# The residual of a text layer as TensorE transposes of a float32 input, with the input's lower half made later by GpSimd

**Profiler page.** One profiled execution on the slowest core, in us unless ns is written; L12 is line 12 of the kernel. 1 busy time (PEld: TensorE's weight loads), 2 busy tenths in 40 slices (PEclk: granted clock), 3 DMA queues, 4 the chain that ended last, 5 costly groups with the idle time before them and its releaser, 6 DMA issues.

```text
span 1122.7 us, 20595 instructions
## 1 busy us (share of the span) xinstructions
PE 974.4 (87%) x5838; PEld 846.0 (75%) x5839; DVE 757.1 (67%) x1967; ACT 602.3 (54%) x1343; POOL 579.8 (52%) x630
## 2 busy tenths in 40 slices
PE   5878999999999999999898872499999999999910
PEld 3668999999999999998666752377777777777710
DVE  1666899999999998998677767244444444444448
ACT  1466776877788777666598853122322322322314
POOL 4523765567667766777617767222222222222336
PEclk8998999999999999999999975699999999999965
DMA  9451001000100000011168226123323322223264
GB/s 273 136 148 61 1 1 66 1 2 1 67 1 1 2 25 2 10 58 58 37 200 265 67 70 227 55 47 49 49 47 48 50 48 47 47 47 48 47 147 133
DMA packets 54751, 75.49 MB, mean 67 GB/s; under 512 B 9366, under 2 KB 46996, under 8 KB 52630
## 3 DMA queue, kind: packets, MB, share of 16 engines
q1 hardware_dynamic: 32926, 49.47, 14.3%
q0 software_dynamic: 16640, 18.53, 9.8%
q10 hardware_dynamic: 5112, 6.59, 2.1%
HBM read 45.38 MB, written 29.14 MB: 66 GB/s over the span
## 4 chain that ended last, share of the span: by engine, by line
PE 68%; POOL 10%; DVE 8%; DMA 4%; issue 4%; ACT 3%; SPq 2%; POOLq 0%; DVEq 0%; ACTq 0%
PE bank L1273 16%; PE bank L1589 10%; PE bank L1338 7%; PE bank L1566 6%; PE bank L1575 5%; PE bank L1574 4%; POOL xrows L1183 3%; PE bank L1333 3%; PE bank L1569 3%; PE bank L1581 2%; POOL xtok L1061 2%; DMA xtok<-in_tok_emb,tokens_s 2%; PE bank L1321 2%; SPq L541 1%; PE bank L1322 1%
## 5 line engine op out<-in xcount | busy, mean ns | idle before, releaser
L1212 POOL DMA_INDIRECT yrows<-arena_b,dest_i x64 | 99.3, 1551 | 267.6 <-ACT arena_b L1018 259.8
L1745 DVE SCALAR_TENSOR_TENSOR arena_b<-bank,sml,arena_b 128x304 f32<-128x304 f32 (+2 forms) x384 | 195.2, 522 | 20.9 <-ACT arena_b L787 18.1
L1273 PE MATMUL bank<-xt_hi,w_hi 128*128 128x308 f32 x512 | 160.0, 312 | 4.6 <-DVE arena_b L1745 3.2
L1273 PE MATMUL bank<-xt_hi,w_lo 128*128 128x308 f32 x512 | 157.3, 307 | 0.0
L1273 PE MATMUL bank<-xt_lo,w_hi 128*128 128x308 f32 x512 | 156.9, 306 | 0.0
L2066 DVE TENSOR_TENSOR arena_b<-bank,arena_b 128x512 f32<-128x512 f32 x64 | 44.2, 691 | 141.1 <-PE bank L1575 77.3
L1099 POOL TENSOR_TENSOR u_halves<-arena_b,u_halves 128x308 fp32r<-128x308 f32 x128 | 110.2, 868 | 29.8 <-ACT arena_b L799 29.7
L1093 POOL TENSOR_TENSOR y_lo<-arena_b,y_hi 128x308 fp32r<-128x308 f32 x128 | 108.1, 859 | 29.1 <-ACT y_hi L811 28.9
L1273 PEld LDWEIGHTS bank<-xt_hi,w_hi 128*128 128x128 f32 x512 | 98.0, 191 | 5.4 <-DVE arena_b L1745 3.5
L1589 PE MATMUL bank<-arena_b 128*128 x384 | 98.6, 393 | 1.1 <-DVE arena_b L2082 0.9
L1273 PEld LDWEIGHTS bank<-xt_hi,w_lo 128*128 128x128 f32 x512 | 98.0, 191 | 0.0
(11 more groups left out here) (212 smaller groups left out, 2650.8 us busy)
## 6 DMA issues: line engine op xcount, KB each, us to landing
arena_b<-xrows SPq DMA_DIRECT2D x64, 129.5 KB, 2.1
wg_raw<-in_w_gate SPq DMA_DIRECT2D x4, 1024.0 KB, 7.5
yrows<-arena_b SPq DMA_DIRECT2D x1, 3648.0 KB, 18.7
h_all<-seq SPq DMA_DIRECT2D x8, 448.0 KB
w_raw<-in_w_in SPq DMA_DIRECT2D x3, 1024.0 KB, 4.8
arena_b<-in_w_down SPq DMA_DIRECT2D x3, 1024.0 KB, 8.4
wu_raw<-in_w_up SPq DMA_DIRECT2D x2, 1024.0 KB, 7.8
wu_s<-in_w_up SPq DMA_DIRECT2D x2, 1024.0 KB, 8.0
```

Of the source, the lines that this page charges most:

```text
L1212: pool.indirect_dma_start(yrows, bass.IndirectOffsetOnAxis(ap=dest_i[:, m:m + 1], axis=0), f_y[m % 2], None, compute_op=ALU.add).then_inc( ...
L1273: mm = pe.matmul(out_, in_half(w, layer, d, slice(c * P, (c + 1) * P)), x[:, d, cols], start=(k == 0), stop=(k == len(pairs) - 1))
L1745: dve.scalar_tensor_tensor(acc[:, :, back_:TXT], x[:, :, 0:TXT - back_], conv_w(s // GROUPS, c, tap), acc[:, :, back_:TXT], ALU.mult, ALU. ...
```

**Timings so far.**

| | us | share of the span |
|---|---|---|
| Time, median of three runs | 1124.95 | |
| Span of the profiled execution | 1122.7 | |
| TensorE matmul busy | 974.4 | 87% |
| TensorE weight load busy | 846.0 | 75% |
| VectorE busy | 757.1 | 67% |
| ScalarE busy | 602.3 | 54% |
| GpSimd busy | 579.8 | 52% |

**Computes.**

```python
def _layer(x, W_in_l, cw, cb, WB, WC, Dv, Wo, g, b):
    xp = x @ W_in_l.T
    x_in, x_gate = jnp.split(xp, 2, axis=-1)
    ...                                    # causal convolution of 4 taps
    u = _silu(jnp.transpose(xc, (0, 2, 1)))
    Bu = u @ WB.T
    ...                                    # h = 0.95 h + 0.05 Bu along the text
    y = hs @ WC.T + Dv * u
    y = y * _silu(x_gate)
    y = y @ Wo.T
    z = y + x
    mu = jnp.mean(z, axis=-1, keepdims=True)
    var = jnp.var(z, axis=-1, keepdims=True)
    return (z - mu) * jax.lax.rsqrt(var + 1e-05) * g + b
```

**Modification.** The turned input is kept in float32 (`xt_full`) beside its upper half, and the residual is two TensorE transposes of it per tile, each of 128 columns and with the plain identity. `xt_lo` is gone. The lower half of a step's input is made two steps ahead, in a ring of two buffers `x_low`: by VectorE for the first two groups as before, by GpSimd for all others, at the end of its step. GpSimd's subtraction right after the turn is gone, as are ScalarE's waits for it, the padded identity and its three copies. To make room, some tiles of the attention and of the experts move from one arena to the other, the first bias operation waits for the transfer that blanks `yrows`, and two operations on the expert table share a buffer, one after the other.

```diff
+def group_cols(step):
+    first = step % GROUPS * GT
+    return slice(first, first + GT)
+
+def input_turned(step):
+    return (step + (step >= GROUPS and step % 2 == 0)) * DC + DC
...
-            xt_lo = text_sb("xt_lo", [P, DC, BATCH * TXT], F32R)
+            xt_full = text_sb("xt_full", [P, DC, BATCH * TXT])
-            ident_r = text_sb("ident_r", [P, 3 * P], F32R)
+            x_low = text_sb("x_low", [P, 2, DC, GT], F32R)
...
             def turned(t, d):
                 act.wait_ge(pe_t, (t + GROUPS) * DC + (d + 1))
-                wait(act, xt_split, (t + GROUPS) * DC + (d - 1))
...
-                act.activation(x_full[d][:, 0:width], bank[B_STATE][:, 0:width], ACT.Identity, bias=bias, scale=weight)
+                act.activation(xt_full[:, d, pair_cols(t, at_, width)], bank[B_STATE][:, 0:width], ACT.Identity, bias=bias,
+                               scale=weight)
...
-            def lower_turned(t, d):
-                pool.wait_ge(act_xt, (t + GROUPS) * DC + d + 1)
-                at_, width = turned_part(t)
-                cols = pair_cols(t, at_, width)
-                pool.tensor_tensor(xt_lo[:, d, cols], x_full[d][:, 0:width], xt_hi[:, d, cols].bitcast(F32), ALU.subtract)\
-                    .then_inc(xt_split, 1)
+            def lower_input(s, d):
+                pool.wait_ge(act_xt, input_turned(s))
+                pool.wait_ge(pe_g, (s - 1) * FC)
+                cols = group_cols(s)
+                pool.tensor_tensor(x_low[:, s % 2, d, :], xt_full[:, d, cols], xt_hi[:, d, cols].bitcast(F32), ALU.subtract)\
+                    .then_inc(x_lowered, 1)
...
             def text_step(i, a, b, o, t):
                 if live(o):
                     row_scale(o)
-                if turns(t):
-                    lower_turned(t, 0)
                 if live(a):
                     lower_u(a, 0)
-                if turns(t):
-                    lower_turned(t, 1)
...
                 if i == STEPS:
                     norm_ahead(1)
+                if i + 2 < STEPS:
+                    lower_input(i + 2, 0)
+                    lower_input(i + 2, 1)
...
             def input_chunk(s, c):
...
-                    pe.wait_ge(xt_split, (s + (s >= GROUPS and s % 2 == 0)) * DC + DC)
+                    pe.wait_ge(x_lowered, s * DC + DC)
...
             def residual(s):
...
                     for d in range(DC):
-                        for half in (xt_hi, xt_lo):
-                            pe.matmul(out_tile(j), half[:, d, rows], ident_r[:, (1 - d) * P:(1 - d) * P + D],
-                                      start=(j in (0, 2, 4) and d == 0 and half is xt_hi), stop=False, skip_group_check=True)
+                        pe.matmul(out_tile(j)[:, d * P:(d + 1) * P], xt_full[:, d, rows], ident, is_transpose=True,
+                                  start=(j in (0, 2, 4) and d == 0), stop=False, skip_group_check=True)
...
             split_input(1)
             embed(2)
             patch_tile(5)
-            split_input(2)
...
-            split_input(3)
...
-            split_input(4)
...
-                    split_input(EMBEDDED)
...
-                if i in (1, 2):
-                    split_input(EMBEDDED + i)
```

More of the change, by code:

```diff
@@ L34 @@
 PAIR_TILES = ((0, 1), (2, 3, 4))
-TURNED = max(sum(PAIR_ROWS[j] for j in tiles) for tiles in PAIR_TILES)
 PADT = TXT + 3
@@ L225, in build @@
         at = [0]
-        arena_b = sb("arena_b", [P, 9856])
+        arena_b = sb("arena_b", [P, 8928])
         at[0] = 0
@@ L241, in build @@
         rstd = part(arena_b, 2 * NT).rearrange("p (k j) -> p k j", k=2)
-        x_full = [part(arena_b, TURNED) for _ in range(DC)]
         pos_s = arena_b[0:TR, at[0]:at[0] + NT * D].rearrange("p (j d) -> p j d", j=NT)
@@ L245, in build @@
                 for k in range(2)]
-        blank = arena_b[0:96, at[0] + 2 * NT * D:at[0] + 2 * NT * D + D]
-        assert at[0] + (2 * NT + 1) * D <= arena_b.shape[1]
+        blank = arena_b[0:96, at[0] + NT * D:at[0] + NT * D + D]
+        assert at[0] + 2 * NT * D <= arena_b.shape[1] and NT * D + D <= BIAS_CUT * 32
         one_hot = arena_b[0:SEQ, at[0]:at[0] + BIAS_CUT * 32].rearrange("p (i b) -> p i b", b=32)
@@ L300, in build @@
         HALF_FFN = EXPERTS * FFN
-        BEFORE_HALVES = (2 * DC * BATCH * TXT + 2 * GT + LAYERS * FC * P + 5 * INNER + 8 * FC * GT + 3 * P
+        BEFORE_HALVES = (2 * DC * BATCH * TXT + 2 * GT + LAYERS * FC * P + 5 * INNER + 8 * FC * GT + 2 * DC * GT
                          + W_COLS)
@@ L325, in build @@
         after_attention = at[0] + WD_COLS
+        in_experts = at[0] + WD_COLS
         m_t = part(arena_a, DC * GS).rearrange("p (c t) -> p c t", c=DC)
@@ L330, in build @@
         wv_s = part(arena_a, DC * D).rearrange("p (c n) -> p c n", c=DC)
-        assert after_attention <= arena_a.shape[1]
+        assert after_attention <= at[0]
+        a_qk = part(arena_a, GS)
+        m_st = part(arena_a, GB * 6, rows=SEQ).rearrange("p (k s) -> p k s", k=GB)
+        m_mv = part(arena_a, GB * 2, rows=SEQ).rearrange("p (k s) -> p k s", k=GB)
+        m_rs = part(arena_a, GB * 2, rows=SEQ).rearrange("p (s k) -> p s k", s=2)
+        lg = part(arena_a, GB * 8, rows=SEQ).rearrange("p (k e) -> p k e", k=GB)
+        top = part(arena_a, GB * 8, rows=SEQ).rearrange("p (k e) -> p k e", k=GB)
+        idx_f = part(arena_a, GB * 8, rows=SEQ).rearrange("p (k e) -> p k e", k=GB)
+        one = [part(arena_a, GB * 8, rows=SEQ).rearrange("p (k e) -> p k e", k=GB) for _ in range(2)]
+        both = part(arena_a, GB * 8, rows=SEQ).rearrange("p (k e) -> p k e", k=GB)
+        before = part(arena_a, GB * 8, rows=SEQ).rearrange("p (k e) -> p k e", k=GB)
+        place = part(arena_a, GB * 8, rows=SEQ).rearrange("p (k e) -> p k e", k=GB)
+        picked = [part(arena_a, GB * 8, rows=SEQ).rearrange("p (k e) -> p k e", k=GB) for _ in range(2)]
+        slot_f = part(arena_a, 2 * GB, rows=SEQ).rearrange("p (r k) -> p r k", r=2)
+        gap = part(arena_a, GB, rows=SEQ)
         at[0] = 0
@@ L369, in build @@
         a_nt = part(arena_b, DC * GS).rearrange("p (c t) -> p c t", c=DC)
-        a_qk = part(arena_b, GS)
         a_q = part(arena_b, GS)
@@ L377, in build @@
         a_x = [part(arena_b, GB * ROW, rows=SEQ).rearrange("p (k d) -> p k d", k=GB) for _ in range(ROW_SETS)]
[L378 to L392, removed]
+        SETS_AT = GB * D + DC * GS + 2 * GS + GB * D + 2 * GS
         wd_s[0], wd_s[1] = (arena_b[:, k * WD_COLS:(k + 1) * WD_COLS] for k in range(2))
@@ L402, in build @@
         passed = part(arena_b, BLOCKS * EXPERTS).rearrange("p (j e) -> p j e", e=EXPERTS)
-        shifts = part(arena_b, BLOCKS * EXPERTS).rearrange("p (j e) -> p j e", e=EXPERTS)
+        shifts = passed
         row_f = part(arena_b, BLOCKS)
@@ L408, in build @@
         x_g = [part(arena_b, ROW) for _ in range(2)]
-        x_raw = [part(arena_b, P) for _ in range(2)]
-        final_at = at[0]
+        assert at[0] <= SETS_AT
         at[0] = SETS_AT + WD_COLS
@@ L414, in build @@
         f_ht = [part(arena_b, FFN).rearrange("p (c t) -> p c t", c=FC) for _ in range(2)]
-        f_y = [part(arena_b, D) for _ in range(2)]
-        at[0] = final_at
+        at[0] = in_experts
+        f_y = [part(arena_a, D) for _ in range(2)]
+        x_raw = [part(arena_a, P) for _ in range(2)]
+        at[0] = 2 * WD_COLS
         y_st = part(arena_b, GB * 6, rows=SEQ).rearrange("p (k s) -> p k s", k=GB)
@@ L433, in build @@
         split_c_hi, split_c = sem("split_c_hi"), sem("split_c")
-        xt_split = sem("xt_split")
+        x_lowered = sem("x_lowered")
         ld_tokw = sem("ld_tokw")
@@ L451, in build @@
         emb_ready = [sem(f"emb_ready{k}") for k in range(2)]
-        ident_ready = sem("ident_ready")
         pe_x, act_acc, dve_tap2, dve_tap1, dve_tap = sem("pe_x"), sem("act_acc"), sem("dve_tap2"), sem("dve_tap1"), sem("dve_tap")
@@ L742, in _ @@
             act.wait_ge(ld_cst, 32)
-            for k in range(3):
-                act.activation(ident_r[:, k * P:(k + 1) * P], ident, ACT.Copy, scale=(0.0, 1.0, 0.0)[k])\
-                    .then_inc(ident_ready, 1)
             def embedded(g, d):
                 act.wait_ge(pe_t, g * 2 + (d + 1))
-                wait(act, xt_split, g * 2 + (d - 1))
-                act.activation(x_full[d][:, 0:GT], bank[7 - d][:, 0:GT], ACT.Copy)
+                act.activation(xt_full[:, d, bass.ds(g * GT, GT)], bank[7 - d][:, 0:GT], ACT.Copy)
                 act.activation(xt_hi[:, d, bass.ds(g * GT, GT)], bank[7 - d][:, 0:GT], ACT.Copy).then_inc(act_xt, 1)
@@ L822, in turned @@
                 act.wait_ge(pe_t, (t + GROUPS) * DC + (d + 1))
-                wait(act, xt_split, (t + GROUPS) * DC + (d - 1))
                 weight, bias = (SML(W_LN + (t // GROUPS * DC + d) * 2 + k) for k in range(2))
-                width = turned_part(t)[1]
-                act.activation(x_full[d][:, 0:width], bank[B_STATE][:, 0:width], ACT.Identity, bias=bias, scale=weight)
```

(21 more changed lines are left out.)

**Predicted.** TensorE was taken to set the pace in 32 text-layer steps, VectorE close behind. Of 19 us freed, 2 us from bias steps plus 11.5 from the others, about 13.5, come off: 1111 us, between 1104 and 1121.

**After the run.** Run time went down by 1.5%.

The kernel with the change took 1109.07 us (median of four, 1105.9 to 1109.44) against 1124.68 us before (median of four). The medians differ by 15.6 us or 1.4%; the ratio, estimated from all runs, is 0.9854, 95% interval 0.984 to 0.9868. 1111 us was predicted, between 1104 and 1121.

A forecast was written before the change was run, and what follows sets the result against it.

The forecast's parts named there:

- The size of what is freed: Residual on TensorE in the text layers: 320 matmuls, 38 us, become 160 transposes, 19 us; 19 us freed, 0.6 per step.
- the step that failed: Text-layer steps, VectorE close behind TensorE: 2 us gained from about nine bias-building steps, 0.5 us from each of 23 others.
- GpSimd: End of each step: two subtractions of about 0.87 us, 1.7 us together, fit into its 3.4 us idle wait for VectorE's statistics.
- the way in which the change could have been slower: GpSimd's two subtractions don't fit, holding TensorE or the row scale some 0.9 us in 32 steps: 1135 us; slower 0.07.
- VectorE's early subtractions: Early on, six inputs' subtractions leave VectorE, where it doesn't set the time: nothing gained.

**Why the prediction was right.**

**The main cause.** The residual takes half the time of TensorE, which sets the pace of the text layers. With the transposes alone in the kernel before, it took 1113.2 us against 1123.2 (ratio 0.9908); with all the rest of the change and the old residual's work on TensorE, 1122.8 us (ratio 0.9999, 0.9983 to 1.0015). The whole change gives 0.9854. That TensorE set the pace shows in the kernel before with less work for VectorE and ScalarE: 1124.3 us, no faster.

**The size of what is freed: right.** The prediction had 19 us, from 320 matmuls of 0.119 us against 160 transposes of 0.12. The traces show twelve matmuls of 1.42 us against six transposes of 0.68, and eight of 0.93 against four of 0.43: 16 x 0.74 + 16 x 0.50 = 19.8 us. With VectorE and ScalarE both given less to do, the kernel with the change took 1101.6 us and the one without 1124.3. That is 22.7 us, or 19 to 25 by the interval of its ratio (0.9775 to 0.9834): within the noise, all that was freed comes back, a part of it through the bias operations told of below. The Trainium skill (TensorE: Matmul & The Clock Gate, PE-mode transpose) gives about 275 ns for one 128x128 transpose in a kernel, measured in bf16. The trace agrees for a single float32 one from its start to its end (median 272 ns, the end being modelled by the profile) but not as a price: they overlap, and one begins 0.105 to 0.115 us after the other. As an estimate from that page's 275 ns, 160 of them would have cost 44 us, more than the 38 of the old residual, and the forecast would have been slower.

**Where part of it is lost: the step that failed.** The prediction counted on a gain of 2 us in all from nine steps in which VectorE also builds the attention bias, and of 0.5 us from each of the other 23 (11.5 us), because VectorE was 92 to 95% busy. The nine gave 5.8 us (1.8 of it by one shorter bias operation) and the others 9.8, so the split was wrong both ways. Whether VectorE builds the bias is not what decides: with three tiles a step goes from 15.12 to 14.40 us with a bias operation in it and from 13.91 to 13.22 without a long one. What matters is the number of tiles, which alternates between two and three. A step whose residual has three tiles gives back 0.7 us in full. In a step whose residual has two, the rows of the other group, three tiles, are normalized and turned, and there other engines are next in line at almost the same time: in the first three layers ScalarE's two copies between the two turns (1.53 us from turn to turn, while TensorE's own work there fell from 1.76 to about 1.25), so that 0.2 us are gained of the 0.5 freed; in the last layer, which turns nothing, VectorE's taps, and next to nothing is gained (14.14 to 14.10 us). With the taps of the convolution shortened on VectorE, the last layer's two-tile steps fell to 13.64 us and the others by 0.1 us at most; with ScalarE's copies shortened as well, the others fell by 0.22 us. The same cuts in the kernel before changed nothing (1124.1 and 1124.3 us, ratios 1.0003 and 1.0006): there TensorE held all these steps.

**Why the total came out nonetheless: luck in part.** From the first state scan of the text to the last, 31 steps, the kernel with the change is 15.6 us shorter in the two profiles. The prediction's two errors, too little for the bias steps and too much for the others, nearly cancel. The rest it didn't see at all: two bias operations of VectorE that took 3.21 and 1.98 us before, while GpSimd was subtracting, take 1.43 and 0.26. That is 3.5 us, of which 0.9 is lost again in the step behind the second (14.15 to 14.85 us, where other two-tile steps give back 0.2), so 2.6 us net; without them the sum is 13.0, near the 13.5 predicted. This gain goes with the new place of GpSimd's subtractions only in company with the shorter residual: by itself the new place was worth nothing. It has a price, too: once a layer VectorE's split of a weight matrix (`wc_halves`) meets the moved subtractions and takes 1.01 to 1.05 us instead of 0.67, and with the old residual's work on TensorE the step around it is 0.3 us longer (14.68 to 15.02 us in one layer). All this is read from the traces and was not tested by a run of its own. It also stays open how much the first two of the 31 steps give: together they take 35.7 to 39.0 us in the profiles of kernels that subtract in the old place, and 38.2 to 38.8 in those with the whole change.

**GpSimd: right.** Its two subtractions at the end of the step fit into the 3.4 us in which it waited for the row statistics; it now waits 1.9 us per step (54.6 / 29), and TensorE never waits for their result. So the way in which the change could have been slower, these subtractions holding TensorE or the row scale by 0.9 us in every step, didn't come about.

**VectorE's early subtractions: right.** They were put at nothing, and the kernel with everything but the transposes took as long as the one before.

**What to carry to other kernels.**

A busy share of 92% says that an engine is close, not that it is the next limit: when the bound engine is relieved, look in each kind of step for the chain that ends just behind it; here a copy out of PSUM between two writes to the same bank, 0.23 us behind, was the limit, with ScalarE only 80% busy. Where steps alternate, compute them separately; an average gave the right sum for a wrong reason. To see what a relief of one engine is worth in full, cut the work of the next ones in both kernels, before and after: only the kernel after gets faster if the limit has moved.

**What the runs showed of the hardware.**

A float32 transpose of 128 columns costs TensorE about as much as a float32r matmul of 256 columns (0.105 to 0.115 us against 0.118, from one to the next).

Some operations of VectorE with their inputs in SBUF and GpSimd's subtractions kept each other waiting, as the timelines show: VectorE's tensor_scalar of 0.26 us became 1.98 and 2.56, and the wait shows as a longer operation, not as idle time. Where VectorE's operation ran in between, GpSimd's three subtractions took 3.65 us instead of 2.5. The Trainium skill (SBUF — State Buffer, Who interferes with whom) calls the port pair of the two an exclusive lock, and the trace agrees; here VectorE, come during the first of three subtractions in a row, got its turn only after the third (262.68 to 264.66 us, GpSimd until 264.58). In other steps it ran right after the one subtraction that it had met, and GpSimd's next took up to 2.05 us instead of 0.85.

Not every operation between SBUF and SBUF is held: VectorE's reduction for the bias took 1.41 us in the midst of three subtractions, as long as elsewhere, and those took their usual 2.5. From the timeline of the kernel before:

```profile
247.25 2.49 POOL L1093 TENSOR_TENSOR y_lo<-arena_b,y_hi 128x308 fp32r<-128x308 f32 x3
...
248.08 1.41 DVE L1695 TENSOR_REDUCE bias_t<-arena_b 114x38 f32<-114x1216 f32 x1
```
